# Weight chunks on GpSimd's DMA queue: pieces of 1 KB in place of rows of 4 KB

### Which function is being tuned?

```python
x = x + _L0_cond_ref(x, cond_8, ...)   # x @ W_base.T + b_base + 2 * sum_e w[b,e] * (x @ As[e].T) @ Bs[e].T
expert = argmax(cond_8, axis=-1)       # one of 8 for each of 32 samples
up = einsum('bsd,bhd->bsh', x, W_up[expert]) + b_up[expert][:, None, :]      # 512 -> 1024
gate = einsum('bsd,bhd->bsh', x, W_gate[expert]) + b_gate[expert][:, None, :]
hidden = silu(up) * gate
out = x + einsum('bsh,bdh->bsd', hidden, W_down[expert]) + b_down[expert][:, None, :]   # 1024 -> 512
```

### What was edited?

A constant of 1024 is passed to the twelve chunk loads that GpSimd's queue issues for each expert. Each row of 4 KB is described in pieces of at most 1 KB. The bytes, their places, the order of the loads and all semaphores are the same. The loads of the first expert (SyncE's queue) and of the biases are not touched.

```diff
@@
+PIECE = 1024
@@
             def load_chunk(run_expert, c):
                 pool.dma_start(raw_chunk(c),
-                               l1_w[bass.ds(run_expert, 1), :, c * CH:(c + 1) * CH].rearrange("a p n -> p (a n)"))\
+                               l1_w[bass.ds(run_expert, 1), :, c * CH:(c + 1) * CH].rearrange("a p n -> p (a n)"),
+                               max_dma_last_dim=PIECE)\
                     .then_inc(raw_loaded[c], 16)
```

### What does the profiler show before the change?

The page is one execution under the profiler, slowest core; times in us unless marked ns, Lnnn a source line. Parts: engine busy times, 40 slices in busy tenths (PEclk is TensorE's granted clock), DMA queues, the critical chain, the costliest instruction groups (busy, mean ns, idle before and its releaser), DMA issues.

```text
span 729.7 us, 11282 instructions
## 1 busy us (share of the span) xinstructions
PE 678.0 (93%) x2897; PEld 551.0 (76%) x2897; DVE 360.1 (49%) x494; ACT 297.4 (41%) x433; POOL 54.7 (7%) x111
## 2 busy tenths in 40 slices
PE   8996999986799998999899999899998989889998
PEld 5775888865688876887688887788876767768886
DVE  5848666641233733564332645223838375522743
ACT  5112323220435543644333635344637393523741
POOL 0000000003000201021000011000203012100000
PEclk9998999998799999999999999999999999999999
DMA  7298787459733666385633396433586859643330
GB/s 260 68 345 251 241 256 234 129 145 365 254 102 101 254 234 230 101 326 209 212 101 115 122 359 223 147 118 109 187 302 234 348 209 371 209 157 114 99 101 30
DMA packets 77554, 145.45 MB, mean 199 GB/s; under 512 B 7009, under 2 KB 42338, under 8 KB 75618
## 3 DMA queue, kind: packets, MB, share of 16 engines
q1 hardware_dynamic: 58464, 82.07, 35.2%
q0 software_dynamic: 13888, 54.53, 20.0%
q10 hardware_dynamic: 5186, 8.67, 3.4%
HBM read 103.83 MB, written 41.42 MB: 199 GB/s over the span
## 4 chain that ended last, share of the span: by engine, by line
PE 55%; DMA 20%; DVE 11%; issue 6%; SPq 4%; ACT 2%; DVEq 1%; ACTq 0%
PE bank L879 18%; PE bank L880 18%; PE bank L881 18%; DMA hid_scratch<-late 10%; DMA late<-hid_scratch 6%; DVE w_lo L663 3%; SPq L281 2%; DMA nat_scratch<-turned 2%; DVE late L776 2%; ACT hid_split L473 2%; DVE early L769 1%; DVE hid_split L783 1%; DMA l_raw<-l_w 1%; DVE xg L727 1%; SPq L234 1%
## 5 line engine op out<-in xcount | busy, mean ns | idle before, releaser
L879 PE MATMUL bank<-w_hi,x_split 128*128 128x512 f32 x520 | 205.0, 394 | 7.0 <-DVE x_split L663 7.0
L880 PE MATMUL bank<-w_lo,x_split 128*128 128x512 f32 x520 | 204.2, 393 | 0.0
L881 PE MATMUL bank<-w_hi,x_split 128*128 128x512 f32 x520 | 204.0, 392 | 0.0
L879 PE MATMUL bank<-w_hi,hid_split 128*128 128x512 f32 x248 | 100.8, 406 | 31.1 <-DVE hid_split L783 23.6
L879 PEld LDWEIGHTS bank<-w_hi,x_split 128*128 128x128 f32 x520 | 98.7, 190 | 29.2 <-issue 4.9
L769 DVE TENSOR_TENSOR early<-bank,early 128x512 f32<-128x512 f32 x64 | 44.1, 689 | 146.7 <-PE bank L881 145.9
L881 PEld LDWEIGHTS bank<-w_hi,x_split 128*128 128x128 f32 x520 | 98.8, 190 | 20.8
L880 PEld LDWEIGHTS bank<-w_lo,x_split 128*128 128x128 f32 x520 | 98.8, 190 | 20.5
L457 ACT ACTIVATE bank<-bias 128x512 f32 (+1 forms) x128 | 75.9, 594 | 67.8 <-DVE early L769 58.1
L880 PE MATMUL bank<-w_lo,hid_split 128*128 128x512 f32 x248 | 99.2, 400 | 0.0
L881 PE MATMUL bank<-w_hi,hid_split 128*128 128x512 f32 x248 | 98.8, 399 | 0.0
(11 more groups left out here) (93 smaller groups left out, 612.4 us busy)
## 6 DMA issues: line engine op xcount, KB each, us to landing
raw<-l_w POOLq DMA_DIRECT2D x42, 512.0 KB, 10.9
raw_late<-l_w POOLq DMA_DIRECT2D x42, 512.0 KB, 6.5
hid_scratch<-late SPq DMA_DIRECT2D x31, 512.0 KB, 2.7
late<-hid_scratch SPq DMA_DIRECT2D x124, 128.0 KB, 2.8
nat_scratch<-turned SPq DMA_DIRECT2D x32, 256.0 KB, 4.5
bias<-l_b POOLq DMA_DIRECT2D x8, 1024.0 KB, 6.9
row<-nat_scratch SPq DMA_DIRECT2D x32, 256.0 KB, 2.9
out<-row SPq DMA_DIRECT2D x32, 256.0 KB, 2.1
```

The costliest lines, as they stand in the source:

```text
L879: nc.tensor.matmul(dst, still_hi, moving_hi, start=first and not onto, stop=False, skip_group_check=onto)
L880: nc.tensor.matmul(dst, still_hi, moving_lo, start=False, stop=False, skip_group_check=onto)
L881: return nc.tensor.matmul(dst, still_lo, moving_hi, start=False, stop=last, skip_group_check=onto)
```

### What were the times without the change?

| what | before |
|---|---|
| time, median of 3 runs (lowest to highest) | 731.99 us (730.06 to 737.88) |
| the profiled execution: its time, its span | 731.6 us, 729.7 us |
| TensorE matmul busy | 678.0 us (93%) |
| VectorE, ScalarE, GpSimd busy | 360.1, 297.4, 54.7 us |
| mean granted TensorE clock | 0.974 |
| DMA packets, bytes, mean rate over the span | 77554, 145.45 MB, 199 GB/s |
| GpSimd's queue: packets, bytes | 13888, 54.53 MB |

### What happened to the run time?

Change in run time: +2.2%.

The change made the kernel slower: 747.51 us (746.82 to 749.5, four runs) against 731.02 us (727.61 to 737.88, four runs), a ratio of 1.0218 with a 95% interval of 1.0141 to 1.0295, which lies above 1. The profiled execution's span grew from 729.7 to 745.7 us.

A forecast was written before the change was run, and what follows sets the result against it. The prediction took TensorE to bound the kernel, with its idle time to be won: about 8 us from the longest wait for the hidden block and 4 to 6 us from the other six, about 12 us off, giving 720 us (711 to 735).

The forecast's parts named there:

- What bounds the change's place: TensorE's idle time where the change acts: the wait for the split hidden block, 23.6 us in seven waits, 11.3 us the longest.
- a 4 KB packet between two packets of the hidden block becomes a 1 KB one: At the DMA engines, if they serve queues packet by packet in turn: four times the packets, so the hidden block passes sooner.
- the 8 us and the 4 to 6 us that were to be won: Waits for the hidden block: about 8 of 11.3 us off the longest, 4 to 6 of 12.3 us off the other six.
- The cost of a row in pieces, 200 to 280 ns: On GpSimd's queue: four 1 KB pieces at 50 to 70 ns each, against about 168 ns for a 3.9 KB packet.
- This should stay hidden: Weights hold the DMA engines 1.2 to 1.7 times as long, but are wanted much later than loaded.
- The way to the other side, near 752 us: Service not by packet, weights occupy the engines longer, seven crossings grow some 3 us each; slower by over 1% had 0.14.

### Why was the prediction wrong?

The main cause of the 16.5 us: cutting each 4 KB row into four pieces left the packets as they were, 13888 on GpSimd's queue before and after, and made a row's packet hold its DMA engine longer, 182 ns instead of 159 ns by the median over the whole run, and 192 ns instead of 159 ns in a stretch of the second burst of loads in which the engines are full. There they moved 349 GB/s instead of 415. The hidden block, which TensorE needs and which goes through DRAM for every sample, meets the weights at each switch of expert. At the first switch it stood beside as many weight packets as before, each longer; TensorE's wait for it grew from 23.6 to 36.3 us. That the pieces do this is shown by a kernel with only the first eight of an expert's twelve chunks cut: a store of the hidden block behind cut chunks took 7.28 us (6.78 before, 7.31 with the change), the next one, behind whole chunks, 5.97 us (6.23 before, 7.38 with the change).

- *What bounds the change's place.* The forecast said that TensorE's wait for the split hidden block, caused by its crossing with the weights, is what can move. Right: that wait makes 12.7 of the 16.0 us by which the profiled span grew. It moved the other way.
- *The step that failed: a 4 KB packet between two packets of the hidden block becomes a 1 KB one.* The pieces did not become packets of their own. During the first switch's load of the hidden block GpSimd's queue moved 883 packets (3.22 MB) before and 882 (3.21 MB) after, in 10.7 and 11.7 us. With pieces of 512 B it was 888 (3.24 MB), in 13.3 us. Had the pieces been the unit of the turns, the weights that go by beside the same block would have shrunk. So the 8 us and the 4 to 6 us that were to be won had no ground: the first store was to fall from 7.78 to about 4 us and took 8.85 us, the first load from 10.76 to about 6 us and took 11.77 us. Whether the engines do serve their queues in turn by packet, the other half of the step, no run settles: beside the block's 512 packets of 1 KB 787 weight packets went by before the change, so it was not one for one. The trace of before held a warning: the small bias loads on the same queue have 8 x 128 rows of 2 KB, and its records show no packet of 2 KB there, but 11264 of 4 KB, which is the 84 x 128 = 10752 chunk rows and 512 more. That queue puts two such rows into one packet, so a row or piece is not its unit. The Trainium skill ("DMA: Bandwidth & Descriptors", section "Queues, rings and completion order") says that an engine turns from one queue to the next at packet granularity, after a whole packet of several descriptors, and its section "SWDGE vs HWDGE vs iDMA" that a packet is preferably up to 4096 B and is the boundary at which the engine switches. By these, pieces that stay in one packet could not change the turns, and the counts above agree; the trace also has 1024 packets of 8 KB there, the longer bias rows, so 4096 B is no ceiling.
- *The cost of a row in pieces, 200 to 280 ns.* Too high: 182 ns by the median of the whole run, 192 ns in the full stretch of the second burst. With 512 B pieces it is 222 and 229 ns. In the full stretch an added piece costs (192 - 159) / 3 = 11 ns, or (229 - 159) / 7 = 10 ns.
- *"This should stay hidden", since no conversion waits for a chunk.* The fact stood; what was drawn from it did not. The weights were not late. What they took from the full engines, the hidden block had to wait for. GpSimd's queue held each engine 13.7 us longer, and the kernel took 16.5 us more. TensorE's idle time makes 11.6 of the 16.0 us by which the span grew; the other 4.4 us are TensorE itself: its mean granted clock was 0.963 for 0.974. The three groups of matmuls on the split hidden block, which follow these waits, took 8.2 us more (420 ns for 406 ns in the first of them), all others together 3.8 us less. Behind the first switch's wait the engine ran at a granted clock of 0.50, the lower of its two levels (1.2 GHz). The row has the stretch, its length, the busy time of the matmuls, the weight loads, VectorE, ScalarE and GpSimd, the granted clock, the DMA share and GB/s:

```profile
188.50:192.00 3.50, 3.50 (x9) 2.73 (x10) 2.37 (x4) 1.85 (x4) 0.00 (x0) 0.50 0.88 313
```

- *The way to the other side, near 752 us, with a chance of 0.14: the weights merely occupy the engines longer.* This was what happened, and 747.51 us is near its price, though partly by luck: it had each of seven crossings grow by some 3 us, and the seven waits grew by 12.7 us in all, 1.8 us each; TensorE's slower matmuls, which it did not have, made up some of the rest. Its premise, that service is not by packet, is not shown. It was given too little chance, because the forecast rested on what a packet would be without asking the trace.
- *Not in the forecast: GpSimd needs 0.75 us to issue a load, up from 0.53 us.* With whole rows and the loads issued nearly as late as that, the kernel took 731.9 us against 729.15 us, a ratio of 1.0034 (0.9992 to 1.0075). So the later issue is the smaller part: some 3 of the 16.5 us, and by the interval's end not over about a third. It acts on the same wait, mostly at the first switch, where the wait was 11.3 us before, 14.1 us with whole rows issued late, and 15.0 us with the change; the other six waits were 12.3, 14.6 and 21.3 us. With pieces on the first eight of twelve chunks alone the kernel took 739.04 us (ratio 1.011), and with 512 B pieces on all 767.26 us (1.0513): the loss goes with how many rows are cut and how finely.

What stays open: the store of the first switch grew from 7.78 to 8.85 us, but the weights' 4 KB packets beside it took 159 ns by the median both times, so their length does not explain it; with whole rows issued later it even took 10.45 us. That the queue's extra 13.7 us and the kernel's 16.5 us are near each other is not explained either. And whether packets that really are 1 KB would let the hidden block through sooner was not tried.

### What carries over to other kernels?

Before a transfer is cut to give others a turn, look in the packet counts for what the queue's packet is; here the count did not move with the pieces, nor did the weights that went by beside the hidden block, and the pieces only lengthened the packets. A load that nothing waits for still has a price when the DMA engines are full: it is paid by whichever transfer on the critical path stands in the same engines. There, look at the engine time that a change adds, here 13.7 us beside a loss of 16.5 us, and not only at whether its data come in time. It is no exact measure: whole rows issued very late added 6.7 us of it and lost 15.1 us.

### What did the runs show of the hardware?

- Four pieces of 1 KB lie in one packet of 4 KB on GpSimd's queue, and cost 23 ns more than one piece by the median of the whole run, 33 ns (192 for 159) in the full stretch of the second burst. Early in a burst they cost nothing: in the changed kernel's first burst, from 169 to 172 us, the median cut row took the 159 ns of a whole one, with the engines already full and at 410 GB/s from 170 us; from 173 us it took 192 ns. No run here shows why the price comes some microseconds late. The Trainium skill ("DMA: Bandwidth & Descriptors", section "Why small descriptors are slow (HBM only)") says that each operation of a DMA carries a fixed 32 bytes of descriptor data over the fabric, which packing into packets does not save. Its direction agrees with the rates of 415, 349 and 299 GB/s for one, four and eight pieces; no run here separates that data from other costs of a piece. By an estimate, 32 bytes at one engine's sixteenth of the 415 GB/s take 1.2 ns, well under the 10 to 11 ns of an added piece, so that they alone would not be enough.
- Uncut packets of other transfers grow beside cut rows: during the first switch's load the hidden block's 1 KB packets took 51, 60 and 68 ns by the median beside weights in one, four and eight pieces.
- GpSimd's issue of a load grew from 0.53 to 0.75 us with four pieces to each of 128 rows, and to 0.88 us with eight.
- Whole rows issued very late, over 17.6 us instead of 8.05 us for a burst, cost 15.1 us although the list of waits shows no conversion waiting for a chunk there either: during the first switch's load 947 packets of GpSimd's queue stood beside the hidden block instead of 883, and TensorE's wait for the block grew from 23.6 to 36.8 us. Spreading this burst did not keep it out of the way.
